# Heads product of a linear attention, head by head in two row halves of the array

**Trace summary.** The page is one execution under the profiler, slowest core; times in us unless marked ns, Lnnn a source line. Parts: engine busy times, 40 slices in busy tenths (PEclk is TensorE's granted clock), DMA queues, the critical chain, the costliest instruction groups (busy, mean ns, idle before and its releaser), DMA issues.

```text
span 350.9 us, 11092 instructions
## 1 busy us (share of the span) xinstructions
PE 324.9 (93%) x3011; PEld 289.8 (83%) x3011; DVE 293.0 (83%) x1133; ACT 243.9 (70%) x744; POOL 210.3 (60%) x373
## 2 busy tenths in 40 slices
PE   7965999999999999999977999989799999999983
PEld 2643788888878888888866999989799999999972
DVE  6657899999979999999995488869787877779986
ACT  1634678888877898888876577757577676676730
POOL 8012142778886888888877177778775454554520
PEclk9995999999999999999999899999999999999997
DMA  6066726000110110101113043333463322226858
GB/s 169 16 178 175 203 84 162 15 31 27 37 37 27 36 28 31 33 27 36 37 35 80 19 85 83 82 82 75 111 117 90 84 64 80 77 68 202 252 161 260
DMA packets 33279, 30.68 MB, mean 87 GB/s; under 512 B 4845, under 2 KB 27464, under 8 KB 33224
## 3 DMA queue, kind: packets, MB, share of 16 engines
q1 hardware_dynamic: 25848, 18.90, 22.1%
q0 software_dynamic: 4224, 9.25, 7.7%
q10 hardware_dynamic: 3152, 1.89, 1.9%
HBM read 16.50 MB, written 13.52 MB: 86 GB/s over the span
## 4 chain that ended last, share of the span: by engine, by line
PE 81%; DVE 5%; DMA 4%; issue 3%; POOL 3%; ACT 2%; SPq 1%; ACTq 0%; DVEq 0%; POOLq 0%
PE ps_out L1680 9%; PE ps_oy L1698 9%; PE ps_oy L1769 8%; PE ps_v L1769 8%; PE ps_out L1759 8%; PE ps_q L1759 6%; PE ps_qT L1668 5%; PE ps_qT L1659 4%; PE ps_oy L1689 4%; PE ps_q L1629 3%; DMA y_dram<-heads_out,place 2%; PE ps_qT L1751 2%; PE ps_oy L1695 2%; PE ps_k L1759 2%; PE ps_v L1629 2%
## 5 line engine op out<-in xcount | busy, mean ns | idle before, releaser
L780 POOL DMA_INDIRECT y_dram<-heads_out,place x68 | 68.4, 1006 | 45.4 <-ACT heads_out L959 36.1
L753 POOL DMA_INDIRECT slots_dram<-rows,row_id x64 | 64.7, 1012 | 20.6 <-issue 19.8
L950 ACT ACTIVATE k_prime<-ps_out,b_T 128x128 f32<-128x128 f32 x105 | 31.1, 366 | 18.3 <-PE ps_out L1759 18.3
L950 ACT ACTIVATE k_prime<-ps_q,b_T 128x128 f32<-128x128 f32 x108 | 31.8, 366 | 15.7 <-PE ps_q L1759 15.6
L1769 PE MATMUL ps_oy<-w_tile,k_prime 128*128 128x128 f32 x288 | 38.6, 277 | 3.2 <-DVE k_prime L1420 2.0
L1769 PE MATMUL ps_v<-w_tile,k_prime 128*128 128x128 f32 x280 | 37.5, 277 | 1.9 <-DVE k_prime L1420 1.3
L1769 PEld LDWEIGHTS ps_oy<-w_tile,k_prime 128*128 128x128 f32 x288 | 35.0, 192 | 4.1 <-issue 4.0
L1680 PE MATMUL ps_out<-context,qT 128*128 128x130 f32 x256 | 37.3, 289 | 0.3 <-ACT context L874 0.3
L1698 PE MATMUL ps_oy<-out_w,oT 128*128 128x136 f32 x256 | 37.5, 290 | 0.0
L1759 PE MATMUL ps_out<-sT,w_tile 128*128 128x128 f32 x280 | 37.1, 275 | 0.0
L1769 PEld LDWEIGHTS ps_v<-w_tile,k_prime 128*128 128x128 f32 x280 | 34.0, 192 | 2.7 <-issue 2.7
(11 more groups left out here) (308 smaller groups left out, 849.1 us busy)
## 6 DMA issues: line engine op xcount, KB each, us to landing
qkv_rows<-slots_dram SPq DMA_DIRECT2D x71, 73.0 KB
y_sum<-y_dram SPq DMA_DIRECT2D x14, 256.0 KB, 3.6
w_all<-in_L_ffn_W SPq DMA_DIRECT2D x1, 2048.0 KB, 13.9
w_all<-in_L_ffn_W SPq DMA_DIRECT2D x8, 256.0 KB, 4.5
out<-h SPq DMA_DIRECT2D x6, 256.0 KB, 4.1
y_dram<-heads_out,place POOLq DMA_INDIRECT x68
y_dram<-y_sum SPq DMA_DIRECT2D x2, 512.0 KB, 6.5
slots_dram<-rows,row_id POOLq DMA_INDIRECT x64, 2.7
```

The costliest lines, as they stand in the source:

```text
L753: nc.gpsimd.indirect_dma_start(slots_dram[:, :], bass.IndirectOffsetOnAxis(row_id[:, place_of(p, a), j, k:k + 1], 0), rows[:, place_of(p, ...
L780: nc.gpsimd.indirect_dma_start(y_dram[:, :], bass.IndirectOffsetOnAxis(place[:, a, :], 0), y[:, a, :], None).then_inc(s_placed[a], 16)
L950: last = nc.scalar.activation(hT[:, a % 2, c, :], ps_up[a % 2][0][:, c * P:c * P + P], ACT.Relu, bias=b1_T[:, bass.ds(experts[0] * FC + c, ...
```

**Starting point.**

- median of 3 runs: 351.21 us (350.32 to 351.76)
- profiled execution, its own time: 352.71 us
- profiled execution, span: 350.9 us
- TensorE matmul busy: 324.9 us (93%)
- TensorE weight loads busy: 289.8 us (83%)
- VectorE busy: 293.0 us (83%)
- ScalarE busy: 243.9 us (70%)
- share of TensorE in the chain that ended last: 81%
- mean granted TensorE clock: 0.975

**Task.**

```python
q_prime = _kernel_fn(q, proj)          # exp of projected q, per head
k_prime = _kernel_fn(k, proj)
k_sum = k_prime.sum(axis=3)
D = jnp.einsum('bhcsf,bhcf->bhcs', q_prime, k_sum)
D_inv = 1.0 / (D + 0.0001)
context = jnp.einsum('bhcsf,bhcsd->bhcfd', k_prime, v)
out = jnp.einsum('bhcsf,bhcfd->bhcsd', q_prime, context)
out = out * D_inv[..., None]
```

**Modification.** The heads product is made of 8 products in place of 4: for each head the 64 rows of `qT` that belong to it, in the upper or the lower half of the array's rows, times that head's 64 x 65 context. Even heads write to the first bank of `ps_out`, odd heads to the second; before, pairs 0 and 1 wrote to the first and pairs 2 and 3 to the second. `context` keeps no zeros, so their memset goes, and ScalarE copies all 128 partitions in one operation in place of two of 64. VectorE's division writes its result in another order.

```diff
@@ -285,7 +285,7 @@
         q_prime = sb("q_prime", [P, 2, HD])
         k_prime = sb("k_prime", [P, 2, HD])
         v_ones = sb("v_ones", [P, 2, HEADS, DH + 1])
-        context = sb("context", [P, 2, HC, 2, DH + 1])
+        context = sb("context", [P, 2, HC, DH + 1])
         qT = sb("qT", [P, 2, HC, P])
         d_inv = sb("d_inv", [P, HEADS])
         heads_out = sb("heads_out", [P, 2, HD])
@@ -652,7 +652,6 @@
             step.done(nc.gpsimd.memset(part_ones[:, :], 0.0))
             for r in range(PARTS):
                 step.done(nc.gpsimd.memset(part_ones[SLOT * r:SLOT * r + 1, :], 1.0))
-            nc.gpsimd.memset(context[:, :, :, :, :], 0.0).then_inc(s_ones, 1)
             step.done(nc.gpsimd.memset(eps_parts[:, :], 0.0))
             for r in range(PARTS):
                 step.done(nc.gpsimd.memset(eps_parts[SLOT * r:SLOT * r + 1, :], D_EPS_PARTS[r]))
@@ -869,9 +868,7 @@
 
             def context_copy(t, a):
                 act.wait_ge(s_c, t + 1)
-
-                nc.scalar.activation(context[0:DH, a, :, 0, :], ps_ctx[0:DH], ACT.Copy)
-                nc.scalar.activation(context[DH:P, a, :, 1, :], ps_ctx[DH:P], ACT.Copy).then_inc(s_cr, 1)
+                nc.scalar.activation(context[:, a, :, :], ps_ctx, ACT.Copy).then_inc(s_cr, 1)
 
             def oT_copy(t, a):
                 act.wait_ge(s_oT, t + 1)
@@ -930,7 +927,7 @@
                     if live(t - 1, TILES):
                         y_copy(t - 1)
 
-            act.wait_ge(s_ones, 3)
+            act.wait_ge(s_ones, 2)
             sequences(sequence)
             exps_of(SEQS - 3, 1)
             row_places(SEQS - 3, 1)
@@ -1102,7 +1099,7 @@
             def divide(t, a):
 
                 nc.vector.tensor_tensor(
-                    heads_out[:, a, :].rearrange("p (r c d) -> p r c d", r=2, c=HC), heads[:, :, :, 0:DH],
+                    heads_out[:, a, :].rearrange("p (c r d) -> p r c d", r=2, c=HC), heads[:, :, :, 0:DH],
                     d_inv[:, :].rearrange("p (r c) -> p r c", r=2)[:, :, :, None].to_broadcast([P, 2, HC, DH]),
                     ALU.mult).then_inc(s_or, 1)
 
@@ -1676,10 +1673,10 @@
                                      skip_group_check=True)
                 pe.wait_ge(s_cr, t + 1)
                 for c in range(HC):
-                    at = c % 2 * 2 * (DH + 1)
-                    last = nc.tensor.matmul(ps_out[:, c // 2, at:at + 2 * (DH + 1)], qT[:, a, c, :],
-                                            context[:, a, c, :, :].rearrange("p r d -> p (r d)"), start=False,
-                                            stop=(c % 2 == 1), skip_group_check=True)
+                    for r in range(2):
+                        half = slice(DH * r, DH * r + DH)
+                        last = nc.tensor.matmul(heads[:, r, c, :], qT[half, a, c, :], context[half, a, c, :],
+                                                start=False, stop=(c == HC - 1), skip_group_check=True)
                 last.then_inc(s_o, 1)
 
             def o_transpose(t, a):
```

**Predicted.** TensorE's chain of matmuls was taken as the bound, with the heads product bound by weight loads: +1 to +7 us over 32 tiles, less 0.3 to 1 us at most for the single copy, gave 353.5 us, range 345 to 367.

**Outcome.** The kernel now needs 2.6% more time.

| | before | after |
|---|---|---|
| median | 351.49 us (350.32 to 351.78, 4 runs) | 360.47 us (359.96 to 361.17, 4 runs) |
| ratio, 95% interval | | 1.0263 (1.0231 to 1.0295) |
| profiled execution, its own time | 352.71 us | 361.17 us |
| profiled execution, span | 350.9 us | 359.4 us |
| mean granted TensorE clock | 0.975 | 0.952 |

The kernel is 9 us slower.

A forecast was written before the change was run, and what follows sets the result against it.

The forecast's parts named there:

- The sum behind the forecast: Whole kernel: heads product +0.04 to +0.2 us a tile, times 32, so +1 to +7 us; ScalarE's copy pays little back.
- multiplied by 32: Attention stage: whatever one tile's heads product gains or loses, 1.00 us of the chain before, is gained or lost 32 times.
- The block is bound by its loads: Heads product: 16 loads of 106 ns each, against about 54 ns of streaming, bind the block, not the columns.
- The halves overlap fully: Heads product: with complete overlap and only 24 ns overhead a pair, 8 pairs of 130 ns take 1.04 us; nothing changes.
- a step of 0.72 of a load: Heads product: halves overlapping as in the context product (39 ns against a 53 ns load) give 76 ns steps, 1.2 us.
- The way to the other side: Heads product: halves load and stream fully in parallel, loads hidden; block 0.62 us, 12 us saved, 339 us in all.
- the forecast's +0.04 to +0.2 us: Heads product, per tile: the added time between complete overlap (1.04 us) and partial overlap (1.2 us).
- The single copy: ScalarE: two copies of 0.38 and 0.39 us become one of about 0.4; TensorE hardly waits, so 0.3 to 1 us at most.

**Why the prediction was right in direction and missed most of the size.**

The forecast was 353.5 us, in a range of 345 to 367, with slower as the likeliest; 360.47 us was measured, 9.0 us more than before where 2 were forecast. The sum behind the forecast went up to 7 us more. The measured time lies above that, and inside the range only by the margin left around the sum.

**The main cause is TensorE's clock in the first two tiles.** In both kernels the clock falls to half (1.2 GHz) in a wait of TensorE of 3.9 us near 26 us. It came back after 10.2 us in the kernel before and after 20.5 us in the changed one, which cost 4.6 of the 8.5 us between the spans in tiles 0 and 1. Of the rest, 1.7 us came in tiles 2 to 30, 1.5 and 1.6 us with two other stretches of half clock, in the setup and in the last tile, and the experts gave 0.9 us back. The kernel before with the product alone changed took 360.48 us, so the whole loss goes with the product. With row halves in these two tiles alone, the other 30 as before, the kernel took 358.82 us against 351.39 us, 7.4 us more, and its profile has the clock at half for 23.9 us. With row halves in the other 30 tiles alone the clock was back after 10.2 us, and the kernel took 4.5 us more. The forecast held no term for the clock: it took the durations of a tile in the middle of the attention and multiplied by 32. That step failed. The page of the profile before has the stretch in its line of the granted clock, where the fourth of 40 slices stands at 5 tenths:

```profile
PEclk9995999999999999999999899999999999999997
```

It was there to ask what the change does to a stretch at half clock.

**Why the clock stayed low is shown in part.** With row halves in those two tiles, the same loads in the same order, but six of the eight products streaming their columns twice, the ratio to the kernel before was 1.0024 (0.9978 to 1.0070) in place of 1.0190. So it isn't the row halves as such that hold the clock down. Two things weaken this: the two ratios come from two chips, and the one profile of the kernel with the second stream caught a long stretch (20.5 us), so the shorter one is seen in the times and the mean clocks alone.

**The block is bound by its loads: right.** A tile's heads product was forecast as 16 loads, each as long as one of 128 columns whatever its rows, and the halved streaming was to gain nothing. Loads of 64 rows by 128 columns took 187 ns, those of 128 rows 190 ns. With 33 columns streamed in place of 65 the block took 1.01 us in place of 1.04. The Trainium skill says so too: in TensorE: Matmul & The Clock Gate, section LDWEIGHTS (loading the stationary operand), the number of columns sets the time of a load and the number of rows doesn't; these rows agree.

**The halves overlap fully: right as a bound, and its price was met by luck.** The forecast lay between 1.04 us (full overlap) and 1.2 us (a step of 0.72 of a load, from the context product's halves), and 1.04 was measured, against 1.00 before. The overlap is full: the 16 loads go in 8 pairs, 7 ns apart within a pair and 111 ns from pair to pair, and take 0.97 us, as the 8 loads before did. With the products of one half first and then those of the other, the block took 1.53 us. That the forecast's 1.04 us, 8 pairs of 106 ns and 24 ns of overhead each, is the measured figure is luck: eight steps of 111 ns are 0.89 us, and the other 0.15 us come once a block and not with every pair. The 0.72 was misread too: in the context product the pairs start 58 ns apart, where one load was put at 53. The way to the other side, in which loads are hidden and the block falls to 0.62 us, is ruled out by the same runs.

**The edges of the block have a price that the forecast lacked.** From start to start of the products, 0.07 us more pass in front of the block (0.13 against 0.06 us) and 0.06 more from its start to that of the k product behind it (1.04 against 0.98): 0.13 us a tile, inside the forecast's +0.04 to +0.2 us, but for another reason than the one given. The loads of the block take 0.97 us before and after; before, its first load and the load behind it started while their forerunners were still under way, and now they don't. With row halves in all tiles and the two copies kept, tiles 3 to 30 took 3.2 us more than before. The Trainium skill, TensorEngine Tiling (Array Packing), section Key Properties, says that a change of the tiling mode drains TensorE; the loads that now wait at both edges agree. No run here separates that from other causes.

**The single copy paid more than the 0.3 to 1 us allowed for it.** In every second tile some small products with the routing mask (the rank product) wait for ScalarE's copy. With row halves but two copies, the time from the v product to the rank product was 0.37 us; with one copy 0.22 us. The timelines, first of the kernel with two copies:

```profile
130.60 0.38 PE L1634 MATMUL ps_v<-qkv_table,change 96*128 96x512 bf16 x1
130.97 0.17 PE L1719 MATMUL ps_qT<-mask,before 128*128 128x8 bf16 x1
```

then of the changed kernel with one:

```profile
130.55 0.38 PE L1626 MATMUL ps_v<-qkv_table,change 96*128 96x512 bf16 x1
130.77 0.17 PE L1704 MATMUL ps_qT<-mask,before 128*128 128x8 bf16 x1
```

With two copies the rank product starts 0.14 us after the end of the second one in each of these tiles; with one copy it starts right behind the v product. 0.15 us in each of 11 tiles is 1.6 us, which is why tiles 3 to 30 lost 3.2 us with two copies and only 1.6 us with one. It was misjudged because the rank product's wait came to no row of the view of waits. In the medians it doesn't show: the row halves took 360.48 us with two copies and 360.47 us with one, and the profile with one copy had an additional stretch of half clock in the setup that cost 1.5 us.

**What to carry to other kernels.**

Splitting a product over halves of the array's rows saved no time here, where loads bind it: each half loads all its columns, and halves that overlap only win back what the doubled loads cost (0.97 us of loads before and after). Let neighbouring products alternate between the halves, and count what is lost at both edges of the block. Look at the granted clock where the kernel starts or resumes: a change to the products there can cost more than in all the later tiles, so test it on the first tiles alone. Zeros that are multiplied are not always waste.

**What the runs showed of the hardware that was not expected.**

- TensorE can be busy all through a stretch, without a gap, and keep the half clock (4.00 of 4.00 us busy from 44 to 48 us, clock 0.50). Busy time in the profile doesn't tell whether the clock will rise.
- With six of eight products in each of two tiles streaming 65 columns a second time for nothing, the ratio to the kernel before was 1.0024 in place of 1.0190 (on two chips).
- The time at half clock varied between executions of one kernel on one chip, with 350.6 to 359.7 us in the kernel before and mean clocks of 0.983 to 0.954.
- Two float32 weight loads of 128 columns in different row halves run side by side: they start 7 ns apart, and the next pair 111 ns later. In the same half, or over all 128 rows, one load follows another after 111 ns.
- Ordering the products half by half doesn't take all the overlap away: three loads of each half still ran side by side, and the 16 took 1.47 us.
- A block of row halves between other products cost 0.13 us a tile, at its two edges.
